# The first sequence's step size by halves on two engines, with two PSUM banks, and its gate SiLU at the second sequence's visit

**Profiler page.** The page is one execution under the profiler, slowest core; times in us unless marked ns, Lnnn a source line. Parts: engine busy times, 40 slices in busy tenths (PEclk is TensorE's granted clock), DMA queues, the critical chain, the costliest instruction groups (busy, mean ns, idle before and its releaser), DMA issues.

```text
span 1549.3 us, 21811 instructions
## 1 busy us (share of the span) xinstructions
PE 1444.4 (93%) x6451; PEld 728.4 (47%) x6451; DVE 1111.5 (72%) x1220; ACT 1225.9 (79%) x1873; POOL 985.0 (64%) x566
## 2 busy tenths in 40 slices
PE   8788898889877888999999999999999999999997
PEld 5444545545544543444444444444444444444443
DVE  1497999998999967899998555555555555555553
ACT  2787787787774588888888888888888888888885
POOL 1077887787797665766676556655566556656664
PEclk9889999999999999999999999999999999999999
DMA  3022222222132100111110000000000000000000
GB/s 92 21 58 65 50 69 69 51 70 67 50 74 68 39 28 15 41 53 44 55 53 17 8 7 1 0 1 8 1 0 1 7 0 0 0 1 8 0 0 7
DMA packets 39571, 46.34 MB, mean 30 GB/s; under 512 B 5836, under 2 KB 37310, under 8 KB 39486
## 3 DMA queue, kind: packets, MB, share of 16 engines
q1 hardware_dynamic: 39486, 45.30, 11.0%
HBM read 43.57 MB, written 1.71 MB: 29 GB/s over the span
## 4 chain that ended last, share of the span: by engine, by line
PE 50%; POOL 24%; issue 17%; DVE 5%; ACT 3%; DMA 1%; POOLq 0%; SPq 0%; DVEq 0%; ACTq 0%
POOL m_lo L1293 12%; PE ysum L1117 7%; PE ysum L1118 7%; PE ysum L1119 7%; PE pair L1108 7%; PE pair L1110 7%; PE pair L1109 7%; POOL hc L776 7%; PE pair L1503 2%; DVE hs L764 1%; POOL rs L417 1%; POOL dt_q L601 1%; PE ysum L680 1%; POOL yb L637 1%; PE post L787 1%
## 5 line engine op out<-in xcount | busy, mean ns | idle before, releaser
L1293 POOL TENSOR_TENSOR m_lo<-m,m_hi 128x990 f16<-128x990 f32 x288 | 620.6, 2156 | 368.9 <-ACT m_hi L1206 368.0
L1200 ACT ACTIVATE m<-pair,b_T 128x495 f32<-128x495 f32 x768 | 488.6, 674 | 120.3 <-PE pair L1110 119.5
L1206 ACT CAST m_hi<-m 128x990 f16<-128x990 f32 x384 | 387.8, 1010 | 22.2 <-DVE m L1287 21.5
L1287 DVE TENSOR_TENSOR m<-m,pre 128x990 f32<-128x990 f32 x216 | 255.0, 1184 | 175.6 <-ACT m L1200 164.3
L1287 DVE TENSOR_TENSOR m<-m,post 128x990 f32<-128x990 f32 x168 | 198.7, 1185 | 148.7 <-ACT m L1200 148.5
L1117 PE MATMUL ysum<-m_hi,w_all 128*128 128x495 f16 x768 | 287.6, 375 | 9.8 <-POOL m_lo L1293 6.7
L1108 PE MATMUL pair<-x_hi,w_all 128*128 128x495 f16 (+1 forms) x768 | 286.9, 374 | 2.1 <-DVE yb L872 1.4
L1119 PE MATMUL ysum<-m_hi,w_all 128*128 128x495 f16 x768 | 286.9, 374 | 0.0
L1109 PE MATMUL pair<-x_lo,w_all 128*128 128x495 f16 (+1 forms) x768 | 286.7, 373 | 0.0
L1110 PE MATMUL pair<-x_hi,w_all 128*128 128x495 f16 (+1 forms) x768 | 286.6, 373 | 0.0
L1118 PE MATMUL ysum<-m_lo,w_all 128*128 128x495 f16 x768 | 286.5, 373 | 0.0
(11 more groups left out here) (266 smaller groups left out, 1365.8 us busy)
## 6 DMA issues: line engine op xcount, KB each, us to landing
cs<-c_rows SPq DMA_DIRECT2D x128, 185.5 KB, 3.0
stage<-in_L_ffn_w_dram SPq DMA_DIRECT2D x32, 512.0 KB, 3.9
out_dram<-o_rows SPq DMA_DIRECT2D x6, 192.0 KB
rows<-in_x_dram SPq DMA_DIRECT2D x1, 704.0 KB, 8.4
rows<-in_x_dram SPq DMA_DIRECT2D x1, 512.0 KB, 6.7
wrow<-in_L_tok_W_dram SPq DMA_DIRECT2D x1, 320.0 KB, 2.8
out_dram<-o_rows SPq DMA_DIRECT2D x5, 55.5 KB
rows<-in_x_dram SPq DMA_DIRECT2D x1, 256.0 KB, 3.5
```

Source lines behind the costliest of these rows:

```text
L1200: act.activation(m[j % BUFS][:, h, :], up_bank[j % 2][h][:, 0:WIDE], ACT.Gelu, scale=1 / (XSCALE * WSCALE), bias=b1_T[:, bass.ds(BLOCKS * ...
L1206: act.copy(m_hi[j % BUFS][:], m[j % BUFS][:]).then_inc(hi_ready, 1)
L1287: dve.tensor_tensor(m[j % BUFS][:], m[j % BUFS][:], bank[:, 0:WIDE].unsqueeze(1).broadcast_to([P, HALVES, WIDE]), ALU.mult).then_inc(m_rea ...
L1293: eng.tensor_tensor(m_lo[j % BUFS][:], m[j % BUFS][:], m_hi[j % BUFS][:], ALU.subtract).then_inc(lo_ready[LO_ON[j]], 1)
```

**Starting point.**

- time, median of 3 runs: 1551.13 us (1549.52 to 1551.36)
- the profiled execution's own time: 1551.22 us
- its span in the profile: 1549.3 us
- TensorE busy: 1444.4 us (93%)
- ScalarE (ACT) busy: 1225.9 us (79%)
- VectorE (DVE) busy: 1111.5 us (72%)
- GpSimd (POOL) busy: 985.0 us (64%)
- granted clock, 56 to 74.6 us: 0.82 of full speed
- granted clock, 74.6 to 117 us: 0.84

**Reference program.**

```python
h = tdnn(x)                               # 5-tap convolution over time, batch norm, ReLU: (8, 371, 128)
u = layernorm(h)                          # the attention-like part, d_inner 256, 16 states
xz = u @ in_proj_w.T; x_in, z = split(xz)
xc = silu(conv3(x_in) + conv_b)
dbc = xc @ x_proj_w.T                     # 1 column of step size, 16 of B, 16 of C
delta = softplus(dbc[..., :1] @ dt_w.T + dt_b)
dA = exp(delta * A);  x_c = (delta * xc) * B
_, hs = associative_scan(dA, x_c)         # over the 371 frames, for each state
y = sum_over_states(hs * C) + xc * D
y = layernorm(y * silu(z)) ;  h = h + y @ out_w.T
h = h + moe(layernorm(h))                 # 64 experts, hidden 256, all computed, top 42 weighted
```

**Modification.** The step size of the first sequence is computed in two halves of the channels: ScalarE works on one while VectorE works on the other. The two step size projections go to two PSUM banks instead of one. VectorE takes over max(v, 0), the copy of the low-rank result to SBUF, and four of the eight batch-norm ReLUs; the additive constants of the two factors move from two ScalarE operations into VectorE's multiplications. The first sequence's z projection is copied to SBUF by VectorE, and its SiLU is done in the visit at the fourth state. The activation table for SiLU is loaded earlier, and 5 of the dummy matmuls that keep TensorE busy are gone. The order of the other matmuls changes.

```diff
@@ -317,6 +317,7 @@
         first_mean = [conv[0], conv[2]]
         first_x = [[conv[1], conv[3]], [ysum[0], ysum[1]]]
         first_z = [[conv[0], post], [post, pre]]
+        first_dt = [conv[2], conv[3]]
         c_rows = [nc.dram_tensor(f"c_rows{i}", (STATES, T), F32).ap() for i in range(2)]
 
         def scan_in(i):
@@ -744,6 +745,7 @@
             if b == 0 and s == SILU_AT:
                 act.preload_act_table_set("silu_and_others")
                 first_silu_x(act, 1)
+                first_silu_z(act, 0)
                 first_silu_z(act, 1)
                 act.preload_act_table_set("natural_log_exp_and_others")
             beside(1)
@@ -989,7 +991,7 @@
             post_stage(eng, SEQS - 2, item, LEFT)
             post_stage(eng, SEQS - 1, item, TAIL)
 
-        UNUSED = {"raw_ready": 2 * 2 * HALVES, "step_ready1": 2}
+        UNUSED = {"raw_ready": 2 * 2 * HALVES, "step_ready1": 2, "dtquad_ready": 1}
 
         def start(eng, events):
             for name in events:
@@ -1028,17 +1030,142 @@
         def first_z_in(pe, b, xn, h):
             pe.matmul(first_z[b][h][:, 0:T], z_T[:, h, :], xn[:, 1:T + 1], start=True, stop=True).then_inc(ev["z_ready"], 1)
 
+        first_act, first_dve = sem("first_act"), sem("first_dve")
+        XC_0, EXP_0, LN_0, REC_0, S2_0, SQ_0 = range(1, 7)
+        Z0_0, POS_0, POS_1, Z0_1, S_0, SERIES_0, SERIES_1, DELTA_0 = range(1, 9)
+
         def first_silu_x(act, b):
             for h in range(HALVES):
                 act.wait_ge(ev["xin_ready"], done(2 * b + h))
                 last = act.activation(xc[b][:, h, :], first_x[b][h][:, 0:T], ACT.Silu, bias=vec[:, 0, h:h + 1])
+                if b == 0 and h == 0:
+                    last.then_inc(first_act, 1)
             last.then_inc(ev["xc_ready"], 1)
 
         def first_silu_z(act, b):
-            for h in range(HALVES):
-                act.wait_ge(ev["z_ready"], done(2 * b + h))
-                last = act.activation(zg[b][:, h, :], first_z[b][h][:, 0:T], ACT.Silu)
+            if b == 0:
+                act.wait_ge(first_dve, Z0_1)
+                last = act.activation(zg[0][:], zg[0][:], ACT.Silu)
+            else:
+                for h in range(HALVES):
+                    act.wait_ge(ev["z_ready"], done(2 * b + h))
+                    last = act.activation(zg[b][:, h, :], first_z[b][h][:, 0:T], ACT.Silu)
             last.then_inc(ev["zg_ready"], 1)
+
+        def copy_z0(dve, h):
+            dve.wait_ge(ev["z_ready"], done(h))
+            dve.tensor_copy(zg[0][:, h, :], first_z[0][h][:, 0:T]).then_inc(first_dve, 1)
+
+        def first_dbc(pe):
+            for h in range(HALVES):
+                if h == 0:
+                    pe.wait_ge(first_act, XC_0)
+                else:
+                    pe.wait_ge(ev["xc_ready"], done(0))
+                last = pe.matmul(pre[:, 0:T], xp_T[:, h, :], xc[0][:, h, :], start=(h == 0), stop=(h == 1))
+            last.then_inc(ev["dbc_ready"], 1)
+
+        def first_dt_in(pe, h):
+            if h == 0:
+                pe.wait_ge(ev["drow_ready"], done(0))
+                pe.wait_ge(ev["xn1_ready"], done(1))
+            pe.matmul(first_dt[h][:, 0:T], dt_row[0:1, h * P:(h + 1) * P], dbc[0:1, :], start=True, stop=True
+                      ).then_inc(ev["dt_ready"], 1)
+
+        def first_step_abs(act, h):
+            act.wait_ge(ev["dt_ready"], done(h))
+            act.activation(dt_abs[:, h, :], first_dt[h][:, 0:T], ACT.Abs, bias=vec[:, 1, h:h + 1]
+                           ).then_inc(ev["dtabs_ready"], 1)
+            act.wait_ge(ev["dtabs_ready"], done(h))
+            last = act.activation(dt_exp[:, h, :], dt_abs[:, h, :], ACT.Exp, scale=-1.0)
+            if h == 0:
+                last.then_inc(first_act, 1)
+                act.wait_ge(first_act, EXP_0)
+            else:
+                last.then_inc(ev["dtexp_ready"], 1)
+                act.wait_ge(ev["dtexp_ready"], done(0))
+            last = act.activation(dt_rec[:, h, :], dt_exp[:, h, :], ACT.Ln, bias=two[:])
+            if h == 0:
+                last.then_inc(first_act, 1)
+                act.wait_ge(first_act, LN_0)
+            else:
+                last.then_inc(ev["dtln_ready"], 1)
+                act.wait_ge(ev["dtln_ready"], done(0))
+            act.activation(dt_rec[:, h, :], dt_rec[:, h, :], ACT.Exp, scale=-1.0
+                           ).then_inc(first_act if h == 0 else ev["dtrec_ready"], 1)
+
+        def first_squares(act, h):
...
+            last = act.activation(dt_s2[:, h, :], dt_s[:, h, :], ACT.Square)
...
+            for i in range(2):
+                last = act.activation(dt_quad[i][:, h, :], dt_s2[:, h, :], ACT.Square, bias=shift[i][:])
+            last.then_inc(first_act if h == 0 else ev["dtsq_ready"], 1)
+
+        def first_dt_positive(dve, h):
+            dve.wait_ge(ev["dtabs_ready"], done(h))
+            dve.tensor_scalar(dt_pos[:, h, :], first_dt[h][:, 0:T], vec[:, 1, h:h + 1], 0.0, ALU.add, ALU.max
+                              ).then_inc(first_dve, 1)
+
+        def first_s_made(dve, h):
...
+            dve.tensor_tensor(dt_s[:, h, :], dt_exp[:, h, :], dt_rec[:, h, :], ALU.mult
+                              ).then_inc(first_dve if h == 0 else ev["dts_ready"], 1)
+
+        def first_delta_made(dve, h):
...
+            last = dve.scalar_tensor_tensor(out=dt_q0[:, h, :], in0=dt_q0[:, h, :], scalar=FACTORS[0][1], in1=dt_s[:, h, :],
+                                            op0=ALU.add, op1=ALU.mult)
...
+            last = dve.scalar_tensor_tensor(out=dt_q0[:, h, :], in0=dt_quad[1][:, h, :], scalar=FACTORS[1][1],
+                                            in1=dt_q0[:, h, :], op0=ALU.add, op1=ALU.mult)
...
+            last = dve.scalar_tensor_tensor(out=delta[0][:, h, :], in0=dt_q0[:, h, :], scalar=LEADING, in1=dt_pos[:, h, :],
+                                            op0=ALU.mult, op1=ALU.add)
...
+            last = dve.tensor_tensor(dx[0][:, h, :], delta[0][:, h, :], xc[0][:, h, :], ALU.mult)
+            if h == 1:
...
+
+        def first_decays(act):
+            for h in range(HALVES):
+                if h == 0:
+                    act.wait_ge(first_dve, DELTA_0)
+                else:
+                    act.wait_ge(ev["delta_ready"], done(0))
+                for st in range(AHEAD):
+                    last = act.activation(dA[st][:, h, 1:T], delta[0][:, h, 1:T], ACT.Exp, scale=a_neg[:, h, st:st + 1])
+                    if h == 1:
+                        last.then_inc(ev["dA_ready"], 1)
 
 
         stage_in = [sem(f"stage{i}_in") for i in range(2)]
@@ -1534,31 +1661,30 @@
             pe.wait_ge(ev["xn1_ready"], done(0))
             for h in range(HALVES):
                 first_x_in(pe, 0, xn1, h)
+            pe.wait_ge(xp_copied, 1)
+            first_dbc(pe)
+            first_z_in(pe, 0, xn1, 0)
+            for h in range(HALVES):
+                first_dt_in(pe, h)
+            first_z_in(pe, 0, xn1, 1)
             pe.wait_ge(out_copied, 1)
             for h in range(HALVES):
                 last = pe.matmul(out_bank[:, 2 * P:2 * P + 1], out_T[:, h, :], vec[:, 4, h:h + 1], start=(h == 0), stop=(h == 1))
             last.then_inc(bias_summed, 1)
-            pe.wait_ge(xp_copied, 1)
-            dt_tensor(pe, 0, "dbc")
-            for h in range(HALVES):
-                first_z_in(pe, 0, xn1, h)
-            dt_tensor(pe, 0, "dt0")
-            keep_awake(pe, conv[1], 5)
-            dt_tensor(pe, 0, "dt1")
-            pe.wait_ge(ev["xn1_ready"], done(1))
+            first_x_in(pe, 1, xn_b, 0)
             pe.wait_ge(bias_ready, 1)
-            for h in range(HALVES):
-                first_x_in(pe, 1, xn_b, h)
-            pe.wait_ge(ev["zg_ready"], done(0))
-            pe.wait_ge(ev["dtabs_ready"], done(1))
-            for h in range(HALVES):
-                first_z_in(pe, 1, xn_b, h)
+            first_x_in(pe, 1, xn_b, 1)
             pe.wait_ge(rw_ready, 1)
             pe.wait_ge(out_copied, 2)
             pe.wait_ge(ones_ready, 3)
             pe.wait_ge(pick_ready, 1)
+            pe.wait_ge(ev["dtabs_ready"], done(1))
+            pe.wait_ge(first_dve, Z0_1)
             for st in range(CAST_AHEAD):
                 cast_states(pe, 0, st)
+            pe.wait_ge(ev["rest_ready"], done(0))
+            for h in range(HALVES):
+                first_z_in(pe, 1, xn_b, h)
             run(pe, in_tensor, dt_tensor, scan_tensor, post_tensor)
             pe.wait_ge(sel_ready, 2)
             pe.wait_ge(b2_ready, 1)
@@ -1625,25 +1751,21 @@
                 act.activation(sq, cen, ACT.Square).then_inc(ev["sq1_ready"], 1)
             first_rsqrt_scalar(act, 0, r0_1, r0sq_1)
             first_rsqrt_scalar(act, 1, r0_2, r0sq_2)
-            for b in range(2, SEQS):
-                rectify(b)
-            act.wait_ge(first_in, FIRST_IN)
-            act.copy(b2_hi[:], b2_in[:]).then_inc(b2_hi_ready, 1)
             act.preload_act_table_set("silu_and_others")
+            rectify(2)
```

(114 more changed lines are left out.)

**Effect.** About level: a run takes 0.33% less time than it did.

The kernel takes 1545.32 us in the median of 7 runs (1543.48 to 1549.53) against 1551.36 us of before (7 runs); the ratio is 0.9967 with a 95% interval of 0.9957 to 0.9976, so 0.24% to 0.43% faster, 3.7 to 6.7 us. The profiled execution took 1543.48 us, its span is 1541.7 us, 7.6 us under the 1549.3 us of before.

The account below looks back on a forecast made before the run. The prediction took the first sequence's step size, one dependent chain of 25.2 us that nothing overlaps, as the bound where the change acts: 1551.1 - 7.1 + 1.1 = 1545.1 us, range 1542.8 to 1548.4.

Parts of the forecast that it names:

- 7.1 us off the chain: First sequence, normalized tokens to first scan product: step size chain shortened, first product by 68.3 instead of 75.4, about 7.1 us.
- 1.1 us given back: Second sequence's visit and first sums: 0.9 us charged for the gate SiLU and 0.2 for the clock.
- ScalarE done at 65.4, product at 68.3: End of the step size chain: ScalarE's squares end near 65.4 instead of 69.8, VectorE's product by 68.3 instead of 75.4.
- the clock's term: First sums over states: 0.2 us charged for TensorE's low clock, as fewer dummy matmuls run.
- GpSimd's fourth product: Behind the first sums: this product waits for them and VectorE behind it; 0.9 us charged for the gate SiLU.
- The rest follows nearly one for one: Behind the first product: scans follow one another on VectorE, so an earlier start should move nearly everything after.
- The way to the other side: Low clock past first sums, TensorE over 2.56 us a state, sequence one's step size late: whole gain gone, 1551.5 us.

**Why the prediction was right, and which term was too small.**

The prediction gave 1545.1 us, 6.0 us less than before, made of 7.1 us off the chain to the first scan product and 1.1 us given back. Measured were 1545.32 us in 7 runs, ratio 0.9967 (0.9957 to 0.9976), and 1544.63 us in 12 more runs. The main cause is the shorter chain that nothing overlaps: from the normalized tokens of the first sequence to its first scan product 19.00 us instead of 25.86, 6.86 us less, of which 4.94 us are still there at the end of that sequence.

That the time came out within 0.2 us of the forecast is in part luck. By the two measured terms, 6.86 and 1.92, the sum would be 1546.4 us. The other 1.1 us of the difference of the medians has no cause that is shown; the traces differ by that much in when the tokens come and in later low-clock stretches. Nor do the times tell the parts of the change apart: with the gate SiLU put back, the lifts put back, or whole-width operations the kernel took 1545.38, 1545.58, and 1547.7 and 1543.73 us. What is said below of the parts comes from the traces.

1. *The SiLU starts earlier, since its table is loaded ahead of two ReLUs instead of behind six, and the low-rank matmuls overlap it: 1.1 us.* Right: the low-rank result was read 6.26 us after the start of the tokens' last step instead of 7.41, 1.15 us less. The load and the ReLUs were not put back alone, so the split between them is not shown.

2. *Two gate SiLUs, a table load and a ReLU (the max(v, 0)) leave the path to the first Abs, about 2.2 us.* Right: 2.00 us. With the gate SiLU alone put back, the first product came 1.59 us later, with the 1.28 us load on the chain and ScalarE idle for 1.55 us where the changed kernel loads. The load costs nothing where the engine waits anyway.

3. *Halves of 0.55 us alternate between the engines, and the lifts fold into VectorE's operations; ScalarE done at 65.4, product at 68.3.* Right in the whole chain's sum (7.1 forecast, 6.86 measured), but the halves have no part in it. From the first Abs to the first product it took 11.23 us instead of 14.94, 3.71 less. The folding brings 1.60 of it: with the lifts (ScalarE's additions of the two constants) put back alone the first product came that much later. Another 1.87 come from the start of this stretch: in the kernel before, the first Exp began 3.09 us after the first Abs, as the second projection waited for that Abs to free the one bank and max(v, 0) stood on ScalarE; with two banks, max(v, 0) on VectorE, a cast moved behind and whole-width operations it began 1.22 us after. These three were not put back, so their shares are not shown. The halving, which gives the change its name, brings nothing: with whole-width operations and all else kept, the first product came after 19.10 us instead of 19.00. ScalarE took 7.42 us for its part instead of 8.45, since Exp over 742 elements takes 0.82 us and over 371 takes 0.51, so two halves cost 0.2 more; VectorE's end was 3.90 us instead of 2.78. The forecast's own times also leave a gap: 65.4 and four operations of 0.57 make 67.7, not 68.3. Measured, VectorE was still busy with the first half for 0.46 us when ScalarE was done, which about fills it. The page "ScalarE: Activation LUTs" of the Trainium skill, section "What ACT_TABLE_LOAD costs", states 186 ns plus 0.833 ns an element for an activation with immediate scale and bias. By that, an estimate is 0.50 and 0.80 us; the trace agrees, with 0.51 and 0.82.

4. *The gate SiLU gives back 0.9 us, the clock 0.2.* The direction was right, the clock's term was mis-sized: 0.71 us and 1.21 us, together 1.92 instead of 1.1. In the changed kernel's trace the second sum over states ran at half clock too (2.68 us for its four matmuls against 1.65 before) and the mean behind it partly (1.02 against 0.79). The path was another than forecast, too: the prediction let VectorE wait behind GpSimd's fourth product, but that was done at 82.62 us, and what VectorE waited for was TensorE itself, 0.81 us for a cast of B behind the first sum and 2.35 us for the mean behind the second, until 84.76. With dummy matmuls in TensorE's idle time ahead of the sums the first two sums took 1.49 and 1.41 us, and the seventh scan came 3.04 us earlier. The reason given, that fewer dummy matmuls run, is not shown: no run put the five back. Ahead of the first sum TensorE was busy for 2.4 us of 9 in both kernels, at 1.2 GHz through most of it; only how far into the sums that lasted differs. The runs without them differ as much among themselves: the second sum took 2.68 us in two executions of the changed kernel, 2.38 and 1.56 with whole-width operations, 2.27 with the gate SiLU put back and 1.93 with the lifts put back; the one at 1.56 gave back 0.6 instead of 1.9 us. So the clock's term is in good part a draw, and with one trace of the kernel before its size as an effect of the change stays open. The page "TensorE: Matmul & The Clock Gate" of the Trainium skill, Part 1, says that "the default state is throttled, and activity releases the throttle"; the trace with the dummy matmuls agrees, 1.00 from 78.6 us on instead of 0.50 until 84.

5. *The rest follows nearly one for one.* Right for the first sequence: the difference of 4.94 us is the same from its seventh to its sixteenth state. Later, low-clock stretches come in one execution and not in another. Of the 7.6 us between the two profiled spans, 2.47 are such a stretch in the third sequence (194 to 205 us at 0.69) that the execution of before had and that of after had not. It is no effect of the change: the profiled executions with the gate SiLU put back, with the lifts put back, and the second one with whole-width operations had it too, at 0.50 between 192 and 194 us. Two measurements of the whole-width kernel gave 1547.7 and 1543.73 us, and the changed kernel's 19 runs lie between 1542.35 and 1549.87.

The way to the other side that the prediction named, the low clock lasting past the first sums, did happen, and cost 1.2 us instead of everything: the full clock came 6 us into the sums, and in the first sequence the scans followed one another again from the seventh state as in the kernel before.

**What to carry to other kernels.**

On a chain that nothing overlaps, look first for work that can leave it (here a table load, a constant folded into the next engine's operation, a SiLU that is needed much later), and weigh splitting by the fixed part of each operation: it was 1.12 us won against 1.03 paid. A gain at a chain's start can shrink at the next place where an engine waits, so follow it some steps on: with the gate SiLU put back, the first product came 1.59 us later and the first sum only 0.89, since the same SiLU was gone from the visit. What shrinks behind that may be the clock of one execution, so take a second trace before reading it as an effect. Ahead of matmuls that others wait for, look at the granted clock of the idle stretch before them, not only at the matmuls.

**What the runs showed of the hardware.**

- The same kernel at the same place draws different clocks: the second sum of the whole-width kernel took 2.38 us in one execution and 1.56 in the other, and the full clock came back within the microsecond from 83 us in one and from 82 us in the other, though the first product was 0.67 us later in the second.
- Filling TensorE's idle time with 23 matmuls of 128 columns held the granted clock at 1.00 for the sums and took 3.04 us off the first sequence, though what was filled lies ahead of the sums, where TensorE had been busy for 2.4 us of 9.3. Over the whole kernel the gain is not shown (1543.38 us in 6 runs against 1544.63 in 12, intervals overlapping).
- A table load took 1.28 us in every profile here, and the next activation could start 0.02 us behind it (58.73 to 60.03 us in the kernel before). Where ScalarE waited for TensorE anyway, it cost nothing (54.05 to 55.33 us in the changed kernel).
